# A graph network on one core: node rounds put behind the scan and cell rounds of two edge phases

**Trace summary.** How to read it: one execution, slowest core, us unless ns; L and a number is a source line. 1 busy time by engine, 2 the same in 40 slices (tenths; PEclk the granted TensorE clock), 3 DMA queues, 4 the chain that set the end, 5 groups by cost and what they waited for, 6 DMA issues and landing times.

```text
span 4930.4 us, 54065 instructions
## 1 busy us (share of the span) xinstructions
PE 3903.3 (79%) x11439; PEld 1839.2 (37%) x11439; DVE 3101.3 (63%) x4476; ACT 2726.2 (55%) x4062; POOL 2518.1 (51%) x2768
## 2 busy tenths in 40 slices
PE   4989899898787777876878889978887778788631
PEld 2444444443333333333434434433343333344431
DVE  3766776666877778775757767756565566554431
ACT  2766666666666666663545556645555555455310
POOL 5343342425777777207747656454415333277376
PEclk9999999999999998998999999989999999899765
DMA  4211111112232332219947535423333333143431
GB/s 59 50 60 49 62 54 48 54 47 65 58 82 57 79 79 61 68 45 122 159 90 188 139 113 161 148 78 100 99 82 91 99 90 99 53 125 102 132 114 36
DMA packets 615179, 430.81 MB, mean 87 GB/s; under 512 B 428655, under 2 KB 431897, under 8 KB 614967
## 3 DMA queue, kind: packets, MB, share of 16 engines
q1 hardware_dynamic: 462473, 360.80, 24.5%
q0 software_dynamic: 76800, 64.99, 8.3%
q10 hardware_dynamic: 75714, 3.14, 1.6%
HBM read 252.30 MB, written 180.01 MB: 88 GB/s over the span
## 4 chain that ended last, share of the span: by engine, by line
PE 26%; issue 9%; POOL 9%; ACT 6%; DVE 6%; DMA 0%; POOLq 0%; DVEq 0%; ACTq 0%; SPq 0%
PE PA L510 10%; PE PB L501 6%; POOL rows L1705 6%; POOL out L1777 3%; PE PB L510 2%; ACT Z L757 1%; ACT R L757 1%; PE PA L542 1%; PE PA L487 1%; ACT R L748 1%; ACT L740 1%; PE PB L487 1%; PE PB L495 1%; PE PA L480 1%; PE PA L534 1%
## 5 line engine op out<-in xcount | busy, mean ns | idle before, releaser
L1705 POOL DMA_INDIRECT rows<-table,gi x1000 | 985.7, 986 | 383.0 <-issue 281.2
L501 PE MATMUL PB<-R,mean_block 128*128 128x512 f32 x1726 | 894.3, 633 | 129.1 <-ACT R L748 114.8
L750 ACT ACTIVATE R<-PB,eps 128x512 f32<-128x512 f32 x863 | 593.1, 687 | 326.9 <-PE PB L501 326.1
L1705 POOL DMA_INDIRECT rows<-in_x,gi x600 | 605.5, 1009 | 212.7 <-issue 170.7
L501 PEld LDWEIGHTS PB<-R,mean_block 128*128 128x128 f32 x1726 | 288.4, 195 | 720.8 <-issue 546.0
L748 ACT ACTIVATE R<-PA,bcent 128x512 f32<-128x512 f32 x569 | 382.6, 687 | 293.0 <-PE PA L510 285.1
L510 PE MATMUL PA<-Y,wcentred 128*128 128x512 f32 x888 | 471.3, 634 | 92.1 <-DVE Y L1097 92.0
L1038 DVE SCALAR_TENSOR_TENSOR X<-PA,bcent,R 128x512 f32<-128x512 f32 x321 | 239.9, 750 | 463.1 <-ACT R L750 452.2
L1107 DVE SCALAR_TENSOR_TENSOR R<-PA,bias,R 128x512 f32<-128x512 f32 x296 | 220.7, 750 | 442.9 <-PE PA L542 255.1
L510 PE MATMUL PA<-X,centre 128*128 128x512 f32 x592 | 330.6, 661 | 101.1 <-ACT X L812 101.1
L1657 POOL COPY gi<-src_slot 128x8 int32 (+1 forms) x125 | 32.0, 256 | 733.1 <-PE PA L487 286.4
(11 more groups left out here) (274 smaller groups left out, 7625.9 us busy)
## 6 DMA issues: line engine op xcount, KB each, us to landing
SAME<-same_d SPq DMA_DIRECT2D x175, 256.5 KB
table<-rows_o SPq DMA_DIRECT2D x150, 256.0 KB, 2.2
table<-rows_o SPq DMA_DIRECT2D x300, 128.0 KB, 2.9
X<-state SPq DMA_DIRECT2D x150, 256.0 KB
DEG<-inv_degree_d SPq DMA_DIRECT2D x100, 256.0 KB
rows<-in_x SPq DMA_DIRECT2D x98, 256.0 KB
out<-rows_o SPq DMA_DIRECT2D x98, 256.0 KB, 3.0
state<-X SPq DMA_DIRECT2D x75, 256.0 KB, 2.0
```

The source lines that it names most:

```text
L501: mm(PB[b][:, :], mean_block[:, :], R[b][:, :], start=True, stop=True)\
L750: lambda b: fn(R[b][:, :], PB[b][:, :], ACT.Abs_reciprocal_sqrt, bias=eps[:, :]))
L1705: g.indirect_dma_start(to[b][:, c * D:c * D + D], None, from_, column_of(gi[b], 8 * k + j))\
```

**Old kernel.**

| what | value |
|---|---|
| time, median of three runs | 4936.24 us (4933.46 to 4938.12) |
| the profiled execution: its own time | 4932.19 us |
| the profiled execution: span | 4930.4 us |
| PE busy | 3903.3 us (79%) |
| DVE busy | 3101.3 us (63%) |
| ACT busy | 2726.2 us (55%) |
| POOL busy | 2518.1 us (51%) |
| mean granted TensorE clock | 0.917 of full speed |
| 160 us of d4 (3430 to 3590): PE, DVE, ACT busy | 130.44, 99.49, 88.49 us |
| 170 us of d5 (3920 to 4090): PE, DVE, ACT busy | 134.06, 103.44, 96.38 us |

**Task.**

```python
def gru_cell(a, h, W_ih, W_hh, b_ih, b_hh):
    gi = a @ W_ih + b_ih
    gh = h @ W_hh + b_hh
    i_r, i_z, i_n = jnp.split(gi, 3, axis=1)
    h_r, h_z, h_n = jnp.split(gh, 3, axis=1)
    r = jax.nn.sigmoid(i_r + h_r)
    z = jax.nn.sigmoid(i_z + h_z)
    n = jnp.tanh(i_n + r * h_n)
    return (1.0 - z) * n + z * h
...
for t in range(2):
    m_in = jnp.concatenate([hv[src], hv[dst], he], axis=1)
    msg = m_in @ W_msg[t] + b_msg[t]
    a = jax.ops.segment_sum(msg, dst, num_segments=N)
    hv = gru_cell(a, hv, W_ih[t], W_hh[t], b_ih[t], b_hh[t])
```

**Patch.** It makes the order within a loop step of d4 and d5 explicit. Before, edge and node rounds were sorted by their evenly spaced positions. Now a node round is issued behind each edge round whose number, counted within its pair, is 0 (the scan round, joint with the turn-out of the pair before) or 2 (the cell round), and behind the last turn-out. Also, at a joint round the two pairs' generators are now advanced by index; the order within a joint round stays. The last, single tile of each phase keeps the old order, and so do the other phases.

```diff
+    BEHIND = {"d4": (0, 2), "d5": (0, 2)}
...
-            edge = (None for at, bs in pairs for _ in edge_rounds(at, bs))
-            node = (None for j in range(batches) for _ in node_rounds((t, j)))
+            edges_of = [iter(edge_rounds(at, bs)) for at, bs in pairs]
+            nodes_of = [iter(node_rounds((t, j))) for j in range(batches)]
...
             order = sorted([((i + 0.5) / n_edge, 0, i) for i in range(n_edge)]
                            + [((i + 0.6) / stretch, 1, i) for i in range(n_node)])
+            if ph in BEHIND and not last:
+                order = [x for i in range(n_edge)
+                         for x in [(0, 0, i)] + [(0, 1, None)] * (i % (ROUNDS[ph] - 1) in BEHIND[ph])]
+                assert sum(nodes for _, nodes, _ in order) == n_node
+                places = iter(range(n_node))
+                order = [(0, nodes, next(places) if nodes else i) for _, nodes, i in order]
             for _, nodes, i in order:
-                stream, count, rounds = (node, n_node, ROUNDS["nodes"]) if nodes else (edge, n_edge, ROUNDS[ph])
-                next(stream)
-                if 0 < i < count - 1 and i % (rounds - 1) == 0:
-                    next(stream)
+                streams, rounds = (nodes_of, ROUNDS["nodes"]) if nodes else (edges_of, ROUNDS[ph])
+                k, joint = i // (rounds - 1), i % (rounds - 1) == 0
+                if joint and k > 0:
+                    next(streams[k - 1])
+                if k < len(streams):
+                    next(streams[k])
```

More of the change, by code:

```diff
@@ L333, in take_turns @@
                            + [((i + 0.6) / stretch, 1, i) for i in range(n_node)])
-            for _, nodes, i in order:
-                stream, count, rounds = (node, n_node, ROUNDS["nodes"]) if nodes else (edge, n_edge, ROUNDS[ph])
-                next(stream)
-                if 0 < i < count - 1 and i % (rounds - 1) == 0:
-                    next(stream)
-            assert next(edge, "over") == "over" and next(node, "over") == "over"
+            if ph in BEHIND and not last:
[4 more added lines that the diff above has]
+                order = [(0, nodes, next(places) if nodes else i) for _, nodes, i in order]
+            for _, nodes, i in order:
+                streams, rounds = (nodes_of, ROUNDS["nodes"]) if nodes else (edges_of, ROUNDS[ph])
[4 more added lines that the diff above has]
+                    next(streams[k])
+            for stream in edges_of + nodes_of:
+                assert next(stream, "over") == "over"
         def each_step(eng, ph, edge_rounds, node_rounds=None, peel=False, fresh=lambda: None):
```

**After the run.** The edit saved 1.4% of the run time.

| what | before | after |
|---|---|---|
| time, median of four runs | 4935.30 us (4933.46 to 4938.12) | 4866.56 us (4859.99 to 4874.39) |
| ratio, with its 95% interval | | 0.9864 (0.9848 to 0.9881) |
| span of the profiled execution | 4930.4 us | 4866.8 us |
| ScalarE table loads | 246 | 234 |
| first to last cell matmul of d4 | 406.1 us | 379.0 us |

The kernel became faster by 68.7 us; the two profiled executions differ by 63.6 us. The last two lines, between the first and the last 64x512 product on the state in each phase, hold all of that: 27.1 us in d4 and 36.8 us in d5. Outside them nothing moved by more than 2.5 us.

A forecast was written before the change was run, and what follows sets the result against it. TensorE was taken as busy four fifths of the time, the rest mostly waits for VectorE. Gains of 15 us in d4 and 24 us in d5 made 39 us off 4936.24: 4897 us, range 4866 to 4930.

The forecast's parts named there:

- the gain in d4, sized at 5 us a step: In d4, node rounds moved behind the cells fill TensorE's wait of 4.58 us: 5 us a step, 15 us over three.
- Some 2 us of the wait remain: Behind d4's cells, the node norm finds ScalarE still at the tanh and a table load, so some 2 us remain.
- The node round ahead of the scans takes back 1 to 2 us.: In d4, VectorE does the node round before the next pair's scans, where the message already waited 0.80 us: 1 to 2 us lost.
- d5, 8 us a step: Last third of each d5 step: scans no longer held up, N7 fills a wait, N8 costs; net about 8 us a step.
- About 5 us for the row norm behind the last turn-out: In d5, N8's row norm on VectorE behind the last turn-out holds up the next step's scans, about 5 us.
- The way to a slower kernel: Scans lose d4's 4.58 us per pair, six step ends 5 us each, d5's gain halves: about 4955 us; chance of slower 0.08.

**Why the prediction was right in direction and mechanism, and short in size.**

It forecast 39 us off, 15 in d4 and 24 in d5 (the two rounds of the gated cell over the edges), for a time of 4897 us in a range from 4866 to 4930. Measured were 68.7 us off, 4866.56 us. That the time lies inside the range is luck: it is half a microsecond from the lower end, and two of the four executions (4859.99 and 4864.47 us) are below it. The profiled executions put 27.1 us of the gain in d4 and 36.8 us in d5, so each phase was sized 12 to 13 us short.

**The main cause.** In d4 TensorE stood idle for 4.58 us behind nine of the twelve cell rounds, because the transposes that turn the cell's result out wait for VectorE's last operation of the cell. The wait was paid twice: the granted clock fell meanwhile, and at the place shown it stood at 0.50 for the next 5.2 us, so that transposes which take 1.11 and 1.04 us took 1.98 and 1.91. A node round in that gap left a wait of 2.70 us or none and, in nine of the twelve places, no slow stretch, and a step (one pass of the phase's loop) went from 136.1 to 125.6 us. In d5 a node round, the node's second cell, stood in VectorE's order ahead of the next edge pair's scans (running sums that its message is computed from), and the message's products waited 8.69 us for them; with that node round behind the scans such a wait is at most 2.1 us, and a step went from 157.0 to 147.1 us. Each was shown by undoing it alone: with the d4 node rounds put behind the message instead of the cell, the kernel took 4911.07 us, and with the one d5 round put back it took 4904.14 us, against 4866.56 us. (The two costs, 44.5 and 37.6 us, add up to more than the gain; in the first the row norm stays behind the step's last turn-out, which costs about 3.6 us a step beside the order before.)

**The step that failed: the gain in d4, sized at 5 us a step, which measured 10.5 us.** The prediction weighed idle time alone, and of that a step lost 4.0 us, near the 5 us forecast. What the slow clock behind the wait costs was put at nothing, without a reason: TensorE's busy time fell by another 6.5 us. The old order with five products of constants in the same wait, which give TensorE nothing useful and let the turn-out start no earlier, took 4911.49 us against 4938.03 us; its d4 step shrank by 6.6 us. The Trainium skill, TensorE: Matmul & The Clock Gate, section "HAM oscillation — how this bites in real kernels", describes this pattern, there with a wait for DMA: a loop whose wait in each pass puts the matmuls behind it on the slow clock every time. The trace agrees, with a clock of 0.50 behind all nine waits of 4.58 us and 1.00 at the place shown where the wait was filled. The rows on record ahead of the prediction held the sign: the message's first products took 2.07 us behind the wait of 8.69 us and 1.12 us behind the one of 0.80 us. The clock row on the profile's page is too coarse to show it: at about 123 us a slice it read 9 tenths in nearly all of d4 before and after.

**"Some 2 us of the wait remain", because ScalarE is still at the tanh and a table load.** Near: the node's variance now waits 2.70 us there. That shorter wait left the clock at 1.00 in six of nine places, and in three it fell again behind it, so the changed kernel still pays a part.

**"The node round ahead of the scans takes back 1 to 2 us."** Right in size: the message's waits for the scans in d4 grew from 1.4 us in two places to 15.3 us in eleven, over 1 us a pair. The faster transposes in front of the message gave some of it back: counted from the start of the turn-out, it began earlier in two pairs of the step (7.7 instead of 8.8 us, 9.6 instead of 10.9) and later in the other two (11.4 instead of 10.3, 12.9 instead of 11.8).

**d5, 8 us a step.** The mechanism was right and the size short: the three steps gained 14.2, 9.9 and 13.4 us. Idle time fell by 10 to 11 us in each. In the first and the third TensorE's busy time fell too, by 3.9 and 2.4 us, and the clock rose from 0.93 to 0.98 and from 0.91 to 0.95, so here too the sum lacked the clock. Most came from the round that had held up the scans, as forecast.

**About 5 us for the row norm behind the last turn-out.** Near: that pair grew from 37.0 to 41.5 us in d5. In d4, seen apart from the gain in front of it (with the node rounds behind the message), it grew from 36.2 to 39.8 us.

**The way to a slower kernel** supposed that the scans would lose as much in each d4 pair as the cell gains. The longest wait for them in d4 is 1.8 us, so this did not happen.

Two things stay open. One is the exact split between clock and idle time: in d4's steady step 6.5 of 10.5 us are TensorE busy time, and the five products gave 6.6 us; the two agree, but the change altered both at once. The other is what the twelve fewer table loads on ScalarE are worth (15 us of its time at 1.28 us each), which no run tested apart; the five products brought their 26.5 us with all 246 loads in place.

**What to carry to other kernels.**

Put filling work behind the round whose result comes back last from the other engines, and ask of each filling round what it puts ahead of the critical engine's next input: the same node cell that fills TensorE in one place held up the scans for 8.7 us in another. Price a TensorE wait that lets the granted clock fall by its idle time and by the slow products behind it, and read the clock from short windows around the wait, not from the row on the profile's page. Where no useful work fits into such a wait, products of constants that end with it can already pay; products that outlast it gave the gain back here (4937.26 us with eight in each wait, 4911.49 us with five, 4938.03 us with none).

**What the runs showed of the hardware that was not expected.**

Added work made a kernel faster: the old order with 45 products of constants, 90 more matmul records (3929.7 us of TensorE busy time against 3903.3), took 26.5 us less. In d4's steps, 17.8 us of it, this came through the clock, since the useful work and its order stayed. At one such place the clock read 1.00 and 1.00 in the wait and behind it, where it had been 0.87 and 0.50:

```profile
3463.40:3468.10 4.70, 4.51 (x11) 1.71 (x9) 4.41 (x8) 0.72 (x1) 0.00 (x0) 1.00 0.00 0
3468.20:3472.00 3.80, 3.80 (x27) 3.28 (x28) 2.99 (x4) 2.48 (x3) 0.95 (x2) 1.00 0.35 106
```

A wait of one length had two outcomes: behind the nine waits of 2.70 us in the changed kernel's d4 steps the clock stayed at 1.00 six times and fell three times, to 0.53 in the window shown above. And a 128x512 f32 product counts as two matmul records and takes 0.88 us at a clock of 1.00, as eight products of constants in 7.03 us show.
